# The first three output steps get an order of their own, a second projection bank, and step 0's turn and scores between the last rounds of the factorisation

## The chip, the cores and the metric

The kernel runs on one core of a Trainium2 chip. The metric is the time of one execution in device microseconds; before the change the median of three runs is 1039.09 us (1037.74 to 1043.40). TensorE (PE in the profile) multiplies matrices, VectorE (DVE), ScalarE (ACT) and GpSimd (POOL) work on elements, and SyncE (SP) issues most of the DMAs. Each engine takes its instructions in the order in which they were written; between engines only semaphores order the work.

## The reference, cut to what matters

8 sequences of 1024 tokens, 256 wide, go through a feed-forward with ternary weights (1024 wide, added at one half), a recurrent attention with 128-wide keys, queries and values, and the same feed-forward again:

```python
x = x + 0.5 * _L0_ffn_ref(_layernorm(x), W1, b1, W2, b2)
x = x + _L0_attn_ref(_layernorm(x), Wq, bq, Wk, bk, Wv, bv, Wo, bo)
x = x + 0.5 * _L0_ffn_ref(_layernorm(x), W1, b1, W2, b2)

def step(carry, qkv):                      # one token of the attention
    A, M = carry
    q, k, v = qkv
    s_t = jnp.sum(k * q, axis=-1, keepdims=True)
    u = k / (jnp.linalg.norm(k, axis=-1, keepdims=True) + EPS)
    Au = jnp.einsum('bij,bj->bi', A, u)
    denom = 1.0 + jnp.sum(u * Au, axis=-1, keepdims=True)
    A = A - jnp.einsum('bi,bj->bij', Au, Au) / denom[..., None]
    z = Au / denom
    M = M + jnp.einsum('bi,bj->bij', v, s_t * z)
    o = jnp.einsum('bij,bj->bi', M, q)
    return ((A, M), o)
```

## The kernel before, in words

The recurrence over single tokens is replaced by work on chunks of 128 tokens. There are 64 pairs of a sequence and a chunk. For each pair two 128 x 128 systems are factorised, all 64 at once: a leaf on VectorE eliminates a 32-wide block of all pairs in 128 lanes, and TensorE applies it to the other blocks with small 32 x 32 matmuls. The execution has three stages: the first feed-forward with the keys, the first factorisation `inv`, and then, in one block of code (`gram_solutions_outputs`), gram products, the second factorisation `ldl` and the outputs with the last feed-forward. The change is at the seam of the last two.

**The end of the factorisation.** The leaf of the last block (`leaf(3)`, L1158 to L1223) runs on VectorE alone. When its turned inverse diagonal is there (L1226), TensorE does the last right side in `done` (L1412): 64 small matrix products in four rounds, one for each bank of `works[0]`, and each round counts up `filled`. ScalarE copies 32 rows of each bank to `W` (L1320), VectorE copies each whole bank to `T` (L1249, `empty_half`) once all four rounds are over, and SyncE then sends the other rows from `T` to `W` by three DMAs (L1099, `keep_rows`). Ahead of the rounds VectorE has computed `s_over_d`, the scale of the values (L1842, L1846), and cleared `M` (L1848). The other PSUM tile, `works[1]`, is empty by then.

**The outputs.** `outputs_feed_forward` handles 512 tokens in each of 16 steps: four pairs, one chunk of four sequences. A step goes through these parts:

- `turn_z` (TensorE, L2063) turns four blocks of `W` into the bank `ps_s`; `copy_zT` (ScalarE, L2010) takes them out; `scores` (TensorE, L2069) multiplies them with the queries, again in `ps_s`; `mask` (VectorE, L1931) takes them out to `sc`.
- `scale_v` (GpSimd, L1879 and L1888) adds the bias to the loaded values and scales them to `vd`.
- `attend` (TensorE, L2082 and L2083) makes the attention's output in the bank `ps_o`; `copy_oT` (ScalarE, L2016) takes it out; `state` (TensorE, L2090) puts the chunk's contribution to the carried state into `ps_o`; `update` (VectorE, L1936) adds it to `M`. `attend` of the next step waits for `update`, since both use `ps_o`.
- `project_out` (TensorE, L2099) multiplies by `wo` in two halves, both in the bank `ps_r`; `residual` (VectorE, L1945) adds each half to x, which has got its bias on GpSimd (`add_bias`, L1894).
- `stats` (VectorE, L1951 to L1957), `rsqrt` (GpSimd, L1899 and L1902) and `normalise` (VectorE, L1965) are the layer norm. `high` (ScalarE, L2021) rounds the result to 16 bits, `split` (GpSimd, L1907) keeps what was rounded off, and `turn` (SyncE, L1862 and L1865) transposes both by DMA.
- `first_product` (TensorE, L2117), `gelu` (ScalarE, L2027 and L2028), `rest` (VectorE, L1973), `second_product` (TensorE, L2129) and `finish` (VectorE, L1980) are the feed-forward in eight slices; `store` writes the result.

The order is a software pipeline written out by hand. Every engine runs a loop over rounds n (`for n in range(NALL)`), and in round n it does the attention of step n, projection and statistics of step n-1, normalise, split and turn of step n-2, first product, gelu and rest of step n-3, second product of step n-4, with the parts placed between the eight slices f. In the first three rounds the feed-forward parts are absent and the same order is left with holes. In round 0 GpSimd runs its `scale_v(0)` ahead of the loop, and `scale_v(1)`, `copy_zT(1)` and `mask(1)` wait for the rows that SyncE sends (`rows_moved`), because the second buffers of `vd`, `zT` and `sc` are carved out of `T` where those rows lie.

PSUM has eight banks: `ps_s`, `ps_o`, `ps_r`, three of `ps_h` for the first product and two of `ps_y` for the second. `ps_h` and `ps_y` lie partly in `works[0]`, where the last rounds are, the first four in `works[1]`.

Of the kernel before, what the change touches and what calls it, by code (L numbers as in the profile page):

```python
# [860 lines left out]
def factorise(nc, ctx, name, m, c, a=None, places=None, keys=None):  # L861
# [277 lines left out]
    def vector(v):  # L1139
# [151 lines left out]
    def scalar(act):  # L1291
# [454 lines left out]
def outputs_feed_forward(nc, ctx, x1, dst, m, c, a, e):  # L1746
# [59 lines left out]

    NALL = NBLOCK + 6

    def on(n, what, *more):
# [45 lines left out]
    def sync(sp):  # L1855
        def turn(n):

            s = n % 2
            sp.wait_ge(xh_done, n + 1)
            if n > 1:  # L1860
                sp.wait_ge(h_done, FC * (n - 1))
            sp.dma_start_transpose(xTh[s][:].rearrange("p t d x -> p (t d) x"),  # L1862
                                   xh[:].rearrange("p t d -> p (t d)")).then_inc(turned[s], 16)
            sp.wait_ge(xl_done, n + 1)
            sp.dma_start_transpose(xTl[s][:].rearrange("p t d x -> p (t d) x"),  # L1865
                                   xl[:].rearrange("p t d -> p (t d)")).then_inc(turned[s], 16)

        for n in range(NALL):
            if 0 < n < NBLOCK - 1:
                load_v(sp, n + 1)  # L1870
            on(n - 2, turn)
            if 0 < n < NBLOCK - 1:
                load_x(sp, n + 1)

    def gpsimd(pool):
        def scale_v(n):
# [36 lines left out]

        pool.wait_ge(bv_in, 16)
        scale_v(0)
        pool.wait_ge(w_in, 32)
        for n in range(NALL):
            on(n - 2, split)
            on(n + 1, scale_v)
            on(n, add_bias)  # L1920
            on(n - 3, add_bias2)
            on(n - 1, rsqrt)

    def vector(v):
        def mask(n):
            v.wait_ge(s_done, n + 1)
            if n == 1:
                rows_moved(v)
            if n > 1:
                v.wait_ge(o_done, n - 1)  # L1930
            nc.vector.tensor_tensor(sc[n % 2], ps_s, c.causal[:].unsqueeze(1).to_broadcast(group), ALU.mult  # L1931
                                    ).then_inc(sc_done, 1)

        def update(n):
# [3 lines left out]
        def residual(n, half):  # L1938
            rows = slice(2 * half, 2 * half + 2)
            v.wait_ge(r_done, 2 * n + half + 1)  # L1940
            if half == 0:
                v.wait_ge(xb_done, n + 1)
                if n >= NX:
                    v.wait_ge(stored[n % 2], 16 * ((n - NX) // 2 + 1))
            nc.vector.tensor_tensor(x2[n % NX][:, rows], ps_r, x[n % 2][:, rows], ALU.add  # L1945
                                    ).then_inc(x2_done, 1)

        def stats(k):
            v.wait_ge(x2_done, 2 * (k + 1))
            for t in range(BT):  # L1950
                i = nc.vector.bn_stats(bn[:, t], x2[k % NX][:, t])  # L1951
            i.then_inc(bn_done, 1)
# [5 lines left out]
            i.then_inc(stats_done, 1)  # L1958

        def normalise(k):  # L1960
# [23 lines left out]
        v.wait_ge(s_done_all, 4)  # L1984
        for n in range(NALL):
            on(n - 2, normalise)
            for f in range(FC):
# [5 lines left out]
                if f == 2:  # L1993
                    on(n, mask)
                if f == 3:
# [7 lines left out]
    def scalar(act):  # L2003
        def copy_zT(n):
            act.wait_ge(z_done, n + 1)
            if n == 1:
                rows_moved(act)
            if n > 1:
                act.wait_ge(s_done, n - 1)
            nc.scalar.activation(zT[n % 2], ps_s, ACT.Copy).then_inc(zT_done, 1)  # L2010

        def copy_oT(n):
            act.wait_ge(o_done, n + 1)
            if n > 1:
# [23 lines left out]

        for n in range(NALL):
            for f in range(FC):  # L2040
                on(n - 3, gelu, f)
                if f == 0:
                    on(n - 2, high)
                    on(n, copy_zT)
                if f == 2:
# [6 lines left out]
    def tensor(pe):  # L2052
        def turn_z(n):
            wait(pe, sc_done, n)
            if n == 0:

                pe.wait_ge(e.stored, e.all_stored)
            if n < 4:
                pe.wait_ge(e.emptied, e.all_emptied - 3 + n)
            elif n % 4 == 0:  # L2060
                pe.wait_ge(e.rows_in[n // 4], 16)
            for k in range(GROUP):
                i = nc.tensor.transpose(ps_s[:, k], m.W[:, GROUP * n + k], c.ident[:])  # L2063
            i.then_inc(z_done, 1)

        def scores(n):
            pe.wait_ge(zT_done, n + 1)
            for k in range(GROUP):
                i = nc.tensor.matmul(ps_s[:, k], zT[n % 2][:, k], m.KK[:, GROUP * n + k], start=True, stop=True)  # L2069
            i.then_inc(s_done, 1)  # L2070

        def attend(n, half):
# [20 lines left out]
        def project_out(n, half):  # L2093
            if n == 0 and half == 0:
                pe.wait_ge(w_in, 32)
            pe.wait_ge(oT_done, n + 1)
            wait(pe, x2_done, 2 * n + half)
            for k in range(2):
                i = nc.tensor.matmul(ps_r[:, k], oT[n % 2][:, 2 * half + k], wo[:], start=True, stop=True)  # L2099
            i.then_inc(r_done, 1)  # L2100

        def first_product(k, f):
# [3 lines left out]
            if k == 0 and f == 0:  # L2106
                pe.wait_ge(e.half_emptied, 4)


# [23 lines left out]

        for n in range(NALL):
            for f in range(FC):
                on(n - 3, first_product, f)
                if f:
                    on(n - 4, second_product, (f - 1) // 2, (f - 1) % 2)
                if f == 0:
                    on(n, turn_z)  # L2140
                if f in (1, 3):
                    on(n - 1, project_out, f // 2)
                if f == 2:
                    on(n, scores)
                if f in (4, 5):
# [5 lines left out]
    o = Names()  # L2151
    e.early, e.early_vector = early, early_vector
    o.sync, o.vector, o.scalar, o.tensor, o.gpsimd = sync, vector, scalar, tensor, gpsimd
    return o

# [130 lines left out]
```

## Time and profile before

| | us |
|---|---|
| median of 3 runs | 1039.09 |
| profiled execution, its own time | 1042.48 |
| its span (first to last instruction) | 1040.4 |
| TensorE busy in the span | 920.8 (89%) |
| VectorE busy | 788.5 (76%) |
| ScalarE busy | 545.6 (52%) |
| GpSimd busy | 304.1 (29%) |
| mean granted TensorE clock (1 is full) | 0.944 |

The shares are means over stages with different limits: in the factorisations VectorE's leaf and TensorE take turns, in the feed-forwards TensorE is always busy. How long a stall near the seam is, and who ends it, is read from the timelines below. A timeline line gives start and duration in us, engine, line of the kernel, operation, output<-input, shapes and count, and in brackets the idle time of that engine before it and what ended it. Matmuls are pipelined: the next one starts before the duration of the one before is over. An f32 matmul of the program is two instructions.

### The profile page before, as it was taken

The page shows a single profiled execution, that of the slowest core. Times are in us where ns is not written, and L with a number is a line of the kernel's source. Part 1 is how long each engine was busy: PE and PEld are TensorE (multiplying, and loading weights), DVE is VectorE, ACT ScalarE, POOL GpSimd, SP SyncE. Part 2 cuts the span into 40 slices and gives each one's busy share as a digit, 9 for nine tenths or more (in the row PEclk, how much of TensorE's full clock was granted, in tenths as well). Part 3 has the DMA queues.
Part 4 walks back from the last instruction along what each step waited for, and adds up shares of the span by engine and source line. Part 5 has one row for each costly group of instructions (what it writes and reads, how often), then busy time and mean ns, then how long its engine had stood idle before and what let it go on. Part 6 is the DMA issues. An engine that isn't in the chain of part 4 may idle for free.

```text
span 1040.4 us, 28820 instructions
## 1 busy us (share of the span) xinstructions
PE 920.8 (89%) x11675; PEld 709.2 (68%) x11675; DVE 788.5 (76%) x2870; ACT 545.6 (52%) x1098; POOL 304.1 (29%) x256
## 2 busy tenths in 40 slices
PE   4799999999999697689898848767899999999998
PEld 1467777777786576577796646656677777777766
DVE  6778788787769999988598989694666666666663
ACT  5578788787855443223344321202555655665673
POOL 4354535445421000000000000004764464464340
PEclk9899999999999898879999868888999999999999
DMA  5344556647327553244600000583433344243131
GB/s 160 75 102 123 130 145 186 156 96 157 98 102 233 174 134 94 64 126 112 173 23 3 5 3 5 153 194 86 103 91 102 72 112 102 72 112 93 41 81 62
DMA packets 170648, 108.03 MB, mean 104 GB/s; under 512 B 79152, under 2 KB 163504, under 8 KB 169904
## 3 DMA queue, kind: packets, MB, share of 16 engines
q1 hardware_dynamic: 153616, 89.35, 34.1%
q10 hardware_dynamic: 16896, 16.78, 5.2%
q8 instruction: 96, 1.57, 0.6%
q14 instruction: 40, 0.33, 0.1%
HBM read 44.96 MB, written 37.75 MB: 79 GB/s over the span
## 4 chain that ended last, share of the span: by engine, by line
PE 35%; DVE 12%; issue 2%; POOL 1%; DMA 1%; ACT 0%; SPq 0%; POOLq 0%; DVEq 0%
PE ldl_work L2129 11%; PE ldl_work L2117 10%; DVE lane_matrix L1180 3%; DVE ldl_rank_one L1173 3%; PE ldl_work L2099 2%; PE ldl_work L1421 1%; PE ldl_work L2090 1%; PE ldl_work L2083 1%; PE ldl_work L2082 1%; PE ldl_work L1695 1%; PE ldl_work L2069 1%; PE ldl_work L1444 1%; DVE ldl_odd_row L1162 1%; DVE lane_rows L1206 1%; DVE ldl_lane_dinv L1167 1%
## 5 line engine op out<-in xcount | busy, mean ns | idle before, releaser
L447 DVE TENSOR_TENSOR ffn_h_rest<-ffn_ps_h,ffn_h_high 128x512 f16<-128x512 f32 x128 | 86.4, 685 | 55.2 <-ACT ffn_ps_h L632 54.7
L1879 POOL TENSOR_TENSOR T<-T,out_bv_rows 128x512 f32<-128x512 f32 x16 | 20.3, 1270 | 365.3 <-DMA out_bv_rows<-in_bqkv 365.3
L631 ACT ACTIVATE ffn_h_high<-ffn_ps_h,b_columns 128x512 f16<-128x512 f32 x128 | 87.9, 687 | 64.7 <-PE ffn_ps_h L713 64.2
L727 PE MATMUL ffn_ps_y<-w_ternary,ffn_h_high 128*128 128x256 f16 x512 | 118.5, 274 | 0.0
L727 PE MATMUL ffn_ps_y<-w_ternary,ffn_h_rest 128*128 128x256 f16 x512 | 118.4, 273 | 0.0
L2129 PE MATMUL ldl_work<-w_ternary,ldl_panels 128*128 128x256 f16 x512 | 118.2, 273 | 0.0
L713 PE MATMUL ffn_ps_h<-ffn_xT_high,w_ternary 128*128 128x512 f16 x256 | 98.5, 385 | 10.3 <-DVE ffn_h_rest L447 10.2
L713 PE MATMUL ffn_ps_h<-ffn_xT_rest,w_ternary 128*128 128x512 f16 x256 | 98.3, 384 | 0.0
L2117 PE MATMUL ldl_work<-out_xT_high,w_ternary 128*128 128x512 f16 x256 | 97.0, 379 | 0.0
L2117 PE MATMUL ldl_work<-out_xT_rest,w_ternary 128*128 128x512 f16 x256 | 97.0, 379 | 0.0
L632 ACT ACTIVATE ffn_ps_h<-ffn_ps_h,b_columns 128x512 f32<-128x512 f32 x128 | 84.1, 657 | 0.0
L2028 ACT ACTIVATE ldl_work<-ldl_work,b_columns 128x512 f32<-128x512 f32 x128 | 84.1, 657 | 0.0
L1973 DVE TENSOR_TENSOR ldl_panels<-ldl_work,ldl_right_side 128x512 f16<-128x512 f32 x64 | 44.2, 691 | 50.7 <-ACT ldl_work L2028 50.3
L1973 DVE TENSOR_TENSOR ldl_panels<-ldl_work,ldl_panel 128x512 f16<-128x512 f32 x64 | 44.2, 690 | 49.4 <-ACT ldl_work L2028 49.2
L2027 ACT ACTIVATE ldl_right_side<-ldl_work,b_columns 128x512 f16<-128x512 f32 x64 | 44.0, 688 | 55.8 <-PE ldl_work L2117 55.2
L2027 ACT ACTIVATE ldl_panel<-ldl_work,b_columns 128x512 f16<-128x512 f32 x64 | 44.1, 689 | 54.8 <-PE ldl_work L2117 54.4
L727 PEld LDWEIGHTS ffn_ps_y<-w_ternary,ffn_h_rest 128*128 128x128 f16 x512 | 50.3, 98 | 17.3 <-issue 0.3
L727 PEld LDWEIGHTS ffn_ps_y<-w_ternary,ffn_h_high 128*128 128x128 f16 x512 | 50.3, 98 | 17.2 <-issue 0.3
L2129 PEld LDWEIGHTS ldl_work<-w_ternary,ldl_panels 128*128 128x128 f16 x512 | 50.1, 98 | 17.0
L2129 PE MATMUL ldl_work<-w_ternary,ldl_panel 128*128 128x256 f16 x256 | 59.3, 273 | 0.0
L2129 PE MATMUL ldl_work<-w_ternary,ldl_right_side 128*128 128x256 f16 x256 | 58.9, 273 | 0.3 <-DVE ldl_panels L1973 0.3
L1180 DVE SCALAR_TENSOR_TENSOR lane_matrix<-inv_rank_one,inv_lane_dinv,lane_matrix 128x480 f32<-128x480 f32 (+14 forms) x120 | 55.4, 461 | 0.0
(222 smaller groups left out, 2350.4 us busy)
## 6 DMA issues: line engine op xcount, KB each, us to landing
ffn_x<-in_x SPq DMA_DIRECT2D x16, 512.0 KB, 4.4
x_scratch<-ffn_x_out ACTq DMA_DIRECT2D x16, 512.0 KB, 3.3
aT_scratch<-ffn_aT SPq DMA_DIRECT2D x16, 512.0 KB, 5.2
inv_aT<-aT_scratch SPq DMA_DIRECT2D x16, 512.0 KB, 5.2
T<-x_scratch SPq DMA_DIRECT2D x16, 512.0 KB, 3.8
uT_scratch<-ffn_uT SPq DMA_DIRECT2D x16, 256.0 KB, 5.1
inv_uT<-uT_scratch SPq DMA_DIRECT2D x16, 256.0 KB, 4.3
qT_scratch<-inv_qT SPq DMA_DIRECT2D x16, 256.0 KB, 3.8
```

The source lines that it names most:

```text
L447: nc.vector.tensor_tensor(hl[n % 2][:, f], ps_h[f % 3][:], hh[n % 2][:, f], ALU.subtract).then_inc(hl_done, 1)
L631: nc.scalar.activation(hh[n % 2][:, f], ps_h[f % 3][:], ACT.Gelu, bias=c.b1[:, f:f + 1])
L632: nc.scalar.activation(ps_h[f % 3][:], ps_h[f % 3][:], ACT.Gelu, bias=c.b1[:, f:f + 1]).then_inc(g_done, 1)
L713: ins = nc.tensor.matmul(ps_h[f % 3][:], c.w1[:, d, f * P:(f + 1) * P], part[s][:, :, d], start=(k == 0), stop=(k == 2 * DC - 1))
L727: ins = nc.tensor.matmul(ps_y[t % 2][:], part[n % 2][:, f, t * P:(t + 1) * P], c.w2[:, f], start=(f == 0 and part is hh), stop=(f == FC - ...
L1173: return note(nc.vector.tensor_tensor(prod[:, own + 1:], M[:, own + 1:, j:j + 1].to_broadcast(shape), R[:, j:j + 1, j + 1:W + j + 1].to_br ...
L1180: return note(nc.vector.scalar_tensor_tensor(out=M[:, own + 1:, window], in0=prod[:, own + 1:], scalar=dl[:, j:j + 1], in1=M[:, own + 1:, ...
L1973: nc.vector.tensor_tensor(hl[k % 2][:, f], ps_h[f % 3], hh[k % 2][:, f], ALU.subtract).then_inc(hl_done, 1)
L2027: nc.scalar.activation(hh[k % 2][:, f], ps_h[f % 3], ACT.Gelu, bias=c.b1[:, f:f + 1])
L2028: nc.scalar.activation(ps_h[f % 3], ps_h[f % 3], ACT.Gelu, bias=c.b1[:, f:f + 1]).then_inc(g_done, 1)
L2117: ins = nc.tensor.matmul(ps_h[f % 3], c.w1[:, d, f * P:(f + 1) * P], part[s][:, :, d], start=(j == 0), stop=(j == 2 * DC - 1))
L2129: ins = nc.tensor.matmul(ps_y[t % 2], part[k % 2][:, f, t * P:(t + 1) * P], c.w2[:, f], start=(f == 0 and part is hh), stop=(f == FC - 1 a ...
```

## The change

Outputs:

- Rounds 0 to 2 of all engines but SyncE's are written out in an order of their own (`BEGIN = 3`); the loop starts at round 3. SyncE's requests keep the order they had.
- Step 0's turn of W runs on TensorE after the second of the last four rounds of the factorisation, its scores after the third (`turn_first`, `score_first`, called in `done`). ScalarE's copy between them stands ahead of the third bank's copy, VectorE's mask ahead of the four bank copies.
- The second half of the projection of steps 0 and 1 goes to another bank, `ps_r2`, which is also the first of `ps_h`; the first product waits until these residuals are taken.
- The second buffers of `vd`, `zT` and `sc` move out of `T` into tiles that the factorisation has done with, so only `copy_oT(1)` still waits for the sent rows.
- GpSimd waits for `s_over_d` ahead of its first instruction, then alternates `scale_v` and `add_bias`; `rsqrt(0)` stands behind `scale_v(2)`.
- VectorE takes the statistics by halves, right behind each half of the residual, and does the split of step 0 itself (`split_first`), GpSimd the others.

```diff
@@ empty_half (VectorE), empty (ScalarE), done (TensorE) @@
+                e.mask_first(v)
                 v.wait_ge(filled, fill_number[NW, what] + 4)
...
+                    if b == 2:
+                        e.copy_first(act)
                     act.wait_ge(filled, fill_number[r, what] + b + 1)
...
                     i.then_inc(filled, 1)
+                    if n == 2 * NQ - 1:
+                        e.turn_first(pe)
+                    if n == 3 * NQ - 1:
+                        e.score_first(pe)
@@ outputs_feed_forward: places @@
-    places = {"v0": (0, 4), "vd": (8, 48), "zT": (12, 52), "sc": (16, 56), "oT": (20, 60), "M": (24, 28)}
+    places = {"v0": (0, 4), "vd": (8,), "zT": (12,), "sc": (16,), "oT": (20, 60), "M": (24, 28)}
...
+    lane = c.M[:].rearrange("p r x -> p (r x)")
+    for i, y in enumerate((zT, sc)):
+        y.append(lane[:, 512 * i:512 * i + 512].rearrange("p (k x) -> p k x", k=GROUP))
+    vd.append(c.lane_ident[:].rearrange("p r x -> p (r x)").rearrange("p (k x) -> p k x", k=GROUP))
...
+    ps_r2 = banks[3].rearrange("p (j a) x -> p j (a x)", j=2)
...
+    BEGIN = 3
+
+    def product_out(n, half):
+
+        return ps_r2 if half and n < BEGIN - 1 else ps_r
@@ sync @@
-        for n in range(NALL):
-            if 0 < n < NBLOCK - 1:
+        load_v(sp, 2)
+        load_x(sp, 2)
+        load_v(sp, 3)
+        turn(0)
+        load_x(sp, 3)
+        for n in range(BEGIN, NALL):
+            if n < NBLOCK - 1:
                 load_v(sp, n + 1)
@@ gpsimd: scale_v and the order @@
             pool.wait_ge(biased, n + 1)
-            if n == 0:
-                pool.wait_ge(s_done_all, 2)
-            if n == 1:
-                rows_moved(pool)
             if n > 1:
                 pool.wait_ge(m_done, n - 1)
...
         pool.wait_ge(bv_in, 16)
+        pool.wait_ge(s_done_all, 2)
         scale_v(0)
         pool.wait_ge(w_in, 32)
-        for n in range(NALL):
+        add_bias(0)
+        scale_v(1)
+        add_bias(1)
+        scale_v(2)
+        rsqrt(0)
+        add_bias(2)
+        scale_v(3)
+        rsqrt(1)
+        for n in range(BEGIN, NALL):
@@ vector: the order @@
+        def split_first():
+
+            v.wait_ge(xh_done, 1)
+            nc.vector.tensor_tensor(xl[:], xn, xh[:], ALU.subtract).then_inc(xl_done, 1)
...
         v.wait_ge(s_done_all, 4)
-        for n in range(NALL):
+        mask(v, 1)
+        for n in range(BEGIN - 1):
+            for half in range(2):
+                residual(n, half)
+                stats_half(n, half)
+            update(n)
+            aggregate(n)
+            if n == 0:
+                normalise(0)
+                mask(v, 2)
+                split_first()
+        for n in range(BEGIN, NALL):
@@ scalar: the order @@
-            if n == 1:
-                rows_moved(act)
...
+        def copy_oT(n):
+            act.wait_ge(o_done, n + 1)
             if n == 1:
                 rows_moved(act)
...
-        for n in range(NALL):
+        copy_zT(act, 1)
+        copy_oT(0)
+        copy_zT(act, 2)
+        copy_oT(1)
+        high(0)
+        copy_oT(2)
+        for n in range(BEGIN, NALL):
@@ tensor: project_out, first_product and the order @@
-            wait(pe, x2_done, 2 * n + half)
+            wait(pe, x2_done, 2 * n + half - (1 if n < BEGIN - 1 else 0))
...
                 pe.wait_ge(e.half_emptied, 4)
+                pe.wait_ge(x2_done, 2 * (BEGIN - 1))
...
-        for n in range(NALL):
+        for n in range(BEGIN):
+            if n + 1 < BEGIN:
+                turn_z(pe, n + 1)
+            attend(n, 0)
+            attend(n, 1)
+            if n + 1 < BEGIN:
+                scores(pe, n + 1)
+                project_out(n, 0)
+                project_out(n, 1)
+            state(n)
+        for n in range(BEGIN, NALL):
```

`turn_first`, `score_first`, `copy_first` and `mask_first` call `turn_z`, `scores`, `copy_zT` and `mask` for step 0; these four functions are moved out of the engines' own functions and are otherwise as before.

## Rows read from the trace of the kernel before

**Rows 1.** Table of stretches: us, busy us of each engine, granted clock, DMA share, GB/s.

```profile
706.60:720.00 13.40, 8.20 (x58) 6.88 (x55) 5.15 (x8) 2.38 (x4) 4.92 (x4) 0.95 0.34 78
...
720.00:734.00 14.00, 10.97 (x72) 9.49 (x71) 8.21 (x27) 2.74 (x4) 10.27 (x8) 0.92 0.50 97
...
734.00:755.00 21.00, 18.60 (x110) 12.26 (x110) 13.40 (x32) 15.61 (x26) 13.90 (x11) 1.00 0.41 106
...
755.00:780.00 25.00, 25.00 (x179) 18.84 (x178) 16.27 (x36) 14.38 (x24) 15.52 (x12) 1.00 0.37 89
```

**Rows 2.** Timeline of TensorE, last rounds to the first full round.

```profile
701.03 5.63 PE L1421 MATMUL ldl_work<-ldl_right_side,ldl_T_turned 32*32 32x128 f32 x128 [9.69 <-DVE ldl_dinv_turned L1226]
...
706.60 0.66 PE L2063 MATMUL ldl_work<-ident,W 128*128 128x128 f32 x4
...
714.20 1.03 PE L2099 MATMUL ldl_work<-out_wo,T 128*128 128x256 f32 x4
...
719.28 2.05 PE L2099 MATMUL ldl_work<-out_wo,T 128*128 128x256 f32 x4 [2.53 <-DVE lane_rows L1945]
...
730.30 0.49 PE L2082 MATMUL ldl_work<-T 128*128 128x128 f32 x2
...
733.04 1.16 PE L2090 MATMUL ldl_work<-T,W 128*128 128x128 f32 x8 [0.69 <-ACT T L2016]
...
734.03 0.38 PE L2117 MATMUL ldl_work<-out_xT_high,w_ternary 128*128 128x512 f16 x1
...
738.98 1.16 PE L2069 MATMUL ldl_work<-KK,T 128*128 128x128 f32 x8 [0.89 <-ACT T L2010]
```

**Rows 3.** Timeline of TensorE, end of the first full round.

```profile
748.84 1.16 PE L2090 MATMUL ldl_work<-T,W 128*128 128x128 f32 x8 [0.98 <-ACT T L2016]
```

**Rows 4.** Timeline of VectorE, leaf's end to the second statistics.

```profile
695.76 0.20 DVE L1200 TENSOR_TENSOR ldl_odd_product<-ldl_odd_row,lane_rows 128x33 f32<-128x33 f32 x1
...
698.95 1.16 DVE L1200 TENSOR_TENSOR ldl_odd_product<-ldl_odd_row,lane_rows 128x33 f32<-128x33 f32 x1
...
706.75 2.48 DVE L1249 COPY T<-ldl_work 128x512 f32<-128x512 f32 x4 [3.43 <-PE ldl_work L1421]
...
719.05 0.68 DVE L1931 TENSOR_TENSOR T<-ldl_work,causal 128x512 f32<-128x512 f32 x1
...
725.35 1.38 DVE L1965 TENSOR_SCALAR out_xn<-lane_rows,out_mean_var,out_rstd 128x256 f32<-128x256 f32 x4 [1.43 <-POOL out_rstd L1902]
...
731.14 1.41 DVE L1951 BATCH_NORM_STATS2 out_bn<-lane_rows 128x6 f32<-128x256 f32 x4
```

**Rows 5.** Timeline of GpSimd in the same stretch.

```profile
698.79 1.26 POOL L1879 TENSOR_TENSOR T<-T,out_bv_rows 128x512 f32<-128x512 f32 x1 [365.34 <-DMA out_bv_rows<-in_bqkv]
...
715.00 1.04 POOL L1888 TENSOR_TENSOR T<-T,out_s_over_d 128x512 f32<-128x512 f32 x1 [10.35 <-DMA W<-T]
...
716.00 2.34 POOL L1894 TENSOR_TENSOR T<-T,out_bo 128x1024 f32<-128x1024 f32 x1
...
718.30 1.27 POOL L1879 TENSOR_TENSOR T<-T,out_bv_rows 128x512 f32<-128x512 f32 x1
...
724.27 1.04 POOL L1902 TENSOR_TENSOR out_rstd<-out_var_eps,minus_half 128x4 f32<-128x4 f32 x1
...
727.89 2.13 POOL L1907 TENSOR_TENSOR out_xn_rest<-out_xn,out_xn_high 128x1024 f16<-128x1024 f32 x1 [2.58 <-ACT out_xn_high L2021]
```

**Rows 6.** Timeline of SyncE's DMA queue: the load of v for step 2.

```profile
711.09 1.14 SPq L1822 DMA_DIRECT2D T<-v_scratch  x1
```

**Rows 7.** DMA issues from 709 to 716 us: count, KB each, us to landing.

```profile
T<-v_scratch SPq DMA_DIRECT2D x1, 256.0 KB, 4.5
```

**Rows 8.** Groups by shape on VectorE, 0 to 300 us: count, busy us, mean ns.

```profile
L186 DVE SCALAR_TENSOR_TENSOR w_ternary<-w_raw,thresholds,KK 128x2048 f16<-128x2048 f32 x2 | 4.7, 2347 | 0.0
```

**Rows 9.** Table of stretches, two single microseconds, columns as in rows 1.

```profile
719.00:720.00 1.00, 0.72 (x2) 0.66 (x3) 0.73 (x2) 0.00 (x0) 0.92 (x2) 0.50 0.00 0
...
722.00:723.00 1.00, 1.00 (x10) 1.00 (x10) 0.97 (x4) 0.00 (x0) 1.00 (x1) 0.94 0.00 0
```

More of the change, by code:

```diff
@@ L1866, in turn @@
                                    xl[:].rearrange("p t d -> p (t d)")).then_inc(turned[s], 16)
-        for n in range(NALL):
-            if 0 < n < NBLOCK - 1:
+        load_v(sp, 2)
[5 more added lines that the diff above has]
+            if n < NBLOCK - 1:
                 load_v(sp, n + 1)
             on(n - 2, turn)
-            if 0 < n < NBLOCK - 1:
+            if n < NBLOCK - 1:
                 load_x(sp, n + 1)
@@ L1922, in gpsimd, with mask, copy_zT, turn_z @@
             on(n - 1, rsqrt)
-    def vector(v):
-        def mask(n):
-            v.wait_ge(s_done, n + 1)
-            if n == 1:
[L1928 to L1932, printed above, removed]
+    def mask(v, n):
+        v.wait_ge(s_done, n + 1)
+        if n > 1:
+            v.wait_ge(o_done, n - 1)
+        nc.vector.tensor_tensor(sc[n % 2], ps_s, c.causal[:].unsqueeze(1).to_broadcast(group), ALU.mult
+                                ).then_inc(sc_done, 1)
+    def copy_zT(act, n):
+        act.wait_ge(z_done, n + 1)
+        if n > 1:
+            act.wait_ge(s_done, n - 1)
+        nc.scalar.activation(zT[n % 2], ps_s, ACT.Copy).then_inc(zT_done, 1)
+    def turn_z(pe, n):
+        wait(pe, sc_done, n)
+        if n == 0:
+            pe.wait_ge(e.stored, e.all_stored)
+        if n < 4:
+            pe.wait_ge(e.emptied, e.all_emptied - 3 + n)
+        elif n % 4 == 0:
+            pe.wait_ge(e.rows_in[n // 4], 16)
+        for k in range(GROUP):
+            i = nc.tensor.transpose(ps_s[:, k], m.W[:, GROUP * n + k], c.ident[:])
+        i.then_inc(z_done, 1)
+    def scores(pe, n):
+        pe.wait_ge(zT_done, n + 1)
+        for k in range(GROUP):
+            i = nc.tensor.matmul(ps_s[:, k], zT[n % 2][:, k], m.KK[:, GROUP * n + k], start=True, stop=True)
+        i.then_inc(s_done, 1)
+    def turn_first(pe):
+        turn_z(pe, 0)
+    def score_first(pe):
+        scores(pe, 0)
+    def copy_first(act):
+        copy_zT(act, 0)
+    def mask_first(v):
+        mask(v, 0)
+    def vector(v):
         def update(n):
@@ L1944, in residual, with stats_half, aggregate @@
                     v.wait_ge(stored[n % 2], 16 * ((n - NX) // 2 + 1))
-            nc.vector.tensor_tensor(x2[n % NX][:, rows], ps_r, x[n % 2][:, rows], ALU.add
+            nc.vector.tensor_tensor(x2[n % NX][:, rows], product_out(n, half), x[n % 2][:, rows], ALU.add
                                     ).then_inc(x2_done, 1)
-        def stats(k):
-            v.wait_ge(x2_done, 2 * (k + 1))
-            for t in range(BT):
+        def stats_half(k, half):
+            v.wait_ge(x2_done, 2 * k + half + 1)
+            for t in (2 * half, 2 * half + 1):
                 i = nc.vector.bn_stats(bn[:, t], x2[k % NX][:, t])
-            i.then_inc(bn_done, 1)
+            if half:
+                i.then_inc(bn_done, 1)
+        def aggregate(k):
             v.wait_ge(bn_done, k + 1)
@@ L1958, in stats @@
             i.then_inc(stats_done, 1)
+        def stats(k):
+            stats_half(k, 0)
+            stats_half(k, 1)
+            aggregate(k)
+        def split_first():
+            v.wait_ge(xh_done, 1)
+            nc.vector.tensor_tensor(xl[:], xn, xh[:], ALU.subtract).then_inc(xl_done, 1)
         def normalise(k):
@@ L1984, in vector @@
         v.wait_ge(s_done_all, 4)
-        for n in range(NALL):
+        mask(v, 1)
[5 more added lines that the diff above has]
+            aggregate(n)
+            if n == 0:
+                normalise(0)
+                mask(v, 2)
+                split_first()
+        for n in range(BEGIN, NALL):
             on(n - 2, normalise)
@@ L1993, in vector @@
                 if f == 2:
-                    on(n, mask)
+                    if n < NBLOCK:
+                        mask(v, n)
                 if f == 3:
@@ L2003, in scalar @@
     def scalar(act):
-        def copy_zT(n):
-            act.wait_ge(z_done, n + 1)
+        def copy_oT(n):
+            act.wait_ge(o_done, n + 1)
             if n == 1:
                 rows_moved(act)
[L2008 to L2013, printed above, removed]
             if n > 1:
@@ L2043, in scalar @@
                     on(n - 2, high)
-                    on(n, copy_zT)
+                    if n < NBLOCK:
+                        copy_zT(act, n)
                 if f == 2:
@@ L2052, in tensor @@
     def tensor(pe):
[L2053 to L2070, printed above, removed]
         def attend(n, half):
@@ L2096, in project_out @@
             pe.wait_ge(oT_done, n + 1)
-            wait(pe, x2_done, 2 * n + half)
+            wait(pe, x2_done, 2 * n + half - (1 if n < BEGIN - 1 else 0))
             for k in range(2):
-                i = nc.tensor.matmul(ps_r[:, k], oT[n % 2][:, 2 * half + k], wo[:], start=True, stop=True)
+                i = nc.tensor.matmul(product_out(n, half)[:, k], oT[n % 2][:, 2 * half + k], wo[:], start=True, stop=True)
             i.then_inc(r_done, 1)
@@ L2138, in tensor @@
                     on(n - 4, second_product, (f - 1) // 2, (f - 1) % 2)
-                if f == 0:
-                    on(n, turn_z)
+                if f == 0 and n < NBLOCK:
+                    turn_z(pe, n)
                 if f in (1, 3):
                     on(n - 1, project_out, f // 2)
-                if f == 2:
-                    on(n, scores)
+                if f == 2 and n < NBLOCK:
+                    scores(pe, n)
                 if f in (4, 5):
@@ L2152, in outputs_feed_forward @@
     e.early, e.early_vector = early, early_vector
+    e.turn_first, e.score_first, e.copy_first, e.mask_first = turn_first, score_first, copy_first, mask_first
     o.sync, o.vector, o.scalar, o.tensor, o.gpsimd = sync, vector, scalar, tensor, gpsimd
```

## The prediction, made before the change was run

> **What bounds the kernel now.** I read the table of stretches first [rows 1], then TensorE's own timeline [rows 2, 3], then the timelines of VectorE and GpSimd and the DMA queue, which its gaps name [rows 4 to 7]. The reader is to see three things. From 755 us on TensorE is busy in every microsecond (25.00 of 25.00) at a clock of 1.00, so what the change saves has to be saved before that, and then it arrives at the end undiminished. From 706.6 to 734 it is busy 19.2 of 27.4 us, from 734 to 755 18.6 of 21: some 10 us of idle time in the start of the outputs, the only stretch that the change touches. And the gaps there are waits for other engines. So I follow two marks: S, the first product of the first feed-forward (734.03 [rows 2]), and the end of that round, where state(3) is issued (748.84 [rows 3]).
>
> What sets S before: GpSimd waits 10.35 us for the W rows (until 715.00), adds a bias (716.00 to 718.34), and only then can a residual be formed [rows 5]. The statistics end in the power of L1902, done at R = 724.27 + 1.04 = 725.31. From R the path is normalise (725.35 [rows 4]), high, zT copy, scores, mask, attend(2) at 730.30, state(2) at 733.04, S: S - R = 8.7.
>
> **Step A, GpSimd's first instruction moves behind s_over_d.** In the last factorisation L1200 takes 1.16 us where its like takes 0.20 [rows 4]; it starts 0.16 after GpSimd's bias (698.79, 1.26 long) and ends 0.06 after it [rows 5]. VectorE is the path there, for the four rounds wait for it [rows 2]. The new wait removes the meeting: -0.96, rounds from 700.07. Queued behind that wait are only GpSimd's own steps; the bias then starts at about 701.4 and vd(0) is there at 703.7, four us before its use. Bounds 0 and -0.96; I take all.
>
> **Step B, a turn and scores between the rounds.** TensorE gets 4 transposes and 8 matmuls of scores in front of the last round: 0.66 and 1.16 by their rows [rows 2], less some overlap, +1.5. The bounds are 1.3 (all at full clock) and 2.7 (all at half). ScalarE's zT copy lies beside the third round, the mask beside the fourth. VectorE's four copies (2.48 [rows 4]) wait for the last fill; the last one ended at 709.23 and now ends at 709.23 - 0.96 + 1.5 = 709.8. SyncE is queued behind it: it sends the W rows and then asks for v of step 2, at 711.09 before, at 711.65 now. That load landed 4.5 after its issue [rows 6, 7]: 716.15. Its other requests keep their order (x of step 2, v of step 3, transposes of step 0); x follows the residual at 713.7, and both land before 719.
>
> **Step C, steps 0 and 1 in their own order.** With scores(0) masked at 707.2, TensorE runs turn(1) 0.45, attend(0) 1.8, scores(1) 0.9 beside ScalarE's oT copy, both projections of step 0 from 710.4 (1.03 each, 0.87 apart), state(0) until 713.3. Two banks take the 2.53 idle us at 719.28 away [rows 2]. VectorE, from 711.5: residual 0.7, two statistics 0.75, residual, statistics, update 0.65, aggregate 0.4 (by the 0.69 of a 512-column operation and 1.41 for four statistics [rows 4]): done at 715.4. x has its bias by then, as GpSimd no longer waits for the W rows. But rsqrt(0) is queued behind scale_v(2), and this waits for the v that lands at 716.15: 1.27 + 1.04, then 0.3 + 1.04, gaps included [rows 5]: R = 719.8 instead of 725.31, 5.5 earlier. Bounds: 716.8, if v were no limit (715.4 + 1.35), and 721.0, with step B all at half clock. The wait for the W rows now stands at copy_oT(1); attend(1) ends near 717, the rows are there by 715.6.
>
> **Step D, from R to attend(2): this leg gets longer.** High and scores no longer stand in front of attend(2), but VectorE's new order does: normalise(0), mask(2), split_first, the two halves of step 1's residual with their statistics, and only then update(1), which frees ps_o for attend(2). xh is ready at R + 2.58 (727.89 - 725.31 [rows 5]). The split on VectorE is not in the trace: an operation with two SBUF operands over 2048 columns takes 2.35 there [rows 8], so 1.2 for 1024; on GpSimd it took 2.13. At R + 2.58 GpSimd is inside scale_v(3): add_bias(2) from R to R + 2.3, then the bias until R + 3.57. The L1200 row shows such an operation starting only when GpSimd's is nearly over, so I take the split as held until R + 3.45 and done at R + 4.66. The mask at 719.05 took its usual 0.68 inside a GpSimd bias (718.30, 1.27 long), but one of its operands is in PSUM. Bounds: R + 3.8 (not held) and R + 5.7 (held behind both of GpSimd's instructions). The rest is 0.7 + 0.75 + 0.7 + 0.75 + 0.65 = 3.55: update(1) at R + 8.2, attend(2) at R + 8.3 = 728.1.
>
> The Trainium skill, "SBUF — State Buffer", section "Who interferes with whom", says that a VectorE instruction with two SBUF inputs and a GpSimd instruction that reads SBUF exclude each other, and that the one issued first keeps the port for its whole length. By that rule the split is held as in the sum; without it the time would come 0.9 earlier. The trace agrees in both places: L1200 (1.16 beside 0.20) and the mask, which has one SBUF input.
>
> **Step E, attend(2) on a cold TensorE.** State(1) is over at about 720.6, and nothing that is queued can run until attend(2): 7.5 idle us. Before, 2.53 idle us ahead of 719.28 were followed by four matmuls in 2.05 where 1.03 is usual [rows 2]; the granted clock was 0.50 (1.2 GHz) in the 719th us and 0.94 in the 722nd [rows 9]. The rise came some 3 us after the restart. Warm, attend(2) to state(2) is 2.74, and state 0.99 (733.04 to 734.03). At half clock attend takes up to 2.0 more (2.74 less the 0.69 that state(2) waits for the copy [rows 2]), state 0.99 more. I take attend cold and state warm, +1.9: S = 728.1 + 2.74 + 1.9 + 0.99 = 733.7, against 734.03. Only 0.3 of the 5.5 is left. Bounds: 731.8 (warm) and 734.8 (both cold). The transposed xn is no limit: its split ends 9 us ahead of S, before it was 4 (727.89 + 2.13). Nor is the new wait for x2_done, which ends before update(1).
>
> **Step F, the first full round.** Before, scores(3) stands 0.89 behind the zT copy [rows 2], which was late because high(1) in front of it waited for normalise(1). Now normalise(1) ends near R + 11.5 = 731.3, before S, and ScalarE runs gelu, high and copy without a wait: -0.9 (bounds 0 and -0.9). The 0.98 ahead of state(3) [rows 3] stays, for it is behind ScalarE's gelus. From there everything moves as a block.
>
> **The sum.** 0.3 + 0.9 = 1.2 us earlier. The profiled execution took 1042.48 (span 1040.4), so it would be 1041.3; it lies 3.4 above the median of the runs, 1039.09, and what carries over is the difference: 1037.9.
>
> **The rivals.** (1) TensorE stays warm and the split is not held: 1.9 and 0.9 more, 1035.1. For it: idle gaps of 0.98 us left the clock at 1.00 [rows 1, 3]; against it: 7.5 us, and L1200. (2) R is set by the statistics, not by v: 3.0 more, 1034.9 alone, 1032 to 1033 with a part of (1). For it: v's 4.5 us contain a queue that may drain sooner; against it: it stands behind the same W rows. (3) The other side: VectorE's longer leg feeds the cold clock. Its place is attend(2). If GpSimd gets the port for both of its instructions (+1.05), TensorE idles still longer, and state(2) (+0.99) and the first two products of the round (0.87 each at full clock, +1.7) run at 1.2 GHz too: 3.8 above the forecast, 1041.7, slower than before. It decides as soon as S falls behind 734.9 (S before and the 0.9 of step F). For it: the leg is 8.3 where it was 5.0 (730.30 - 725.31); against it: it needs a clock that rises later than after 719.28. (4) The change does not do what it says: the lead at R is given back whole and normalise(1) is late again, 1039.1. Against it: the wait of 10.35 us is plainly gone.
>
> **How the numbers follow.** A measurement of this kernel can tell about 0.5%, 5.2 us, from no change: the limits are 1033.9 and 1044.3. Forecast, 1036.3 to 1039.5: 0.43. Rival 1: 0.2, a third of it beyond 1033.9. Rival 2: 0.18, nearly all beyond it, since an early R also leaves TensorE less time to cool. Rival 3: 0.13; rival 4: 0.06; a quarter of both beyond 1044.3. So faster 0.25, slower 0.05, no change that can be told 0.7. The range from 1033.0 to 1041.6 takes in the bounds of steps D to F, rival 1 and half of rivals 2 and 3.
>
> **What would show it.** A: L1200's last call at 0.20. B: the last copy of L1249's done near 709.8. C: the first rsqrt done near 719.8, behind a scale_v that a DMA released. D: a split on VectorE of about 2.1, its wait included. E: a clock of 0.50 at attend(2), S near 733.7. F: no idle time before scores(3). The prediction is wrong if R comes before 718, if the split takes 1.2, or if the clock is 1.00 at attend(2).

## The result and the profile after

The change made the kernel slower: 1043.6 us median against 1040.51 for the kernel before (20 runs of each), a ratio of 1.003 with a 95% interval of 1.0019 to 1.0041. The forecast was 1037.9, 1.2 us faster than the 1039.09 of the first three runs; the time came 3.1 us slower than the kernel before, outside the range, and on the other side.

The profiled execution took 1043.82 us (span 1041.8; before 1042.48 and 1040.4). T0, the start of the last rounds on TensorE, moves by microseconds from one execution to the next with what lies ahead of it (699.39 in this one, 697.99 to 701.76 in the variants below), so the marks below are counted from T0. R is the end of the power that ends rsqrt(0) on GpSimd, S the start of the first product of the first feed-forward, and state(3) the start of step 3's state products, at the end of the first full round. The forecast's column is its absolute marks less its own T0 of 700.07. (One profile below, that of the kernel where GpSimd waits for the split, is of a disturbed execution; its marks are left out of the sums.)

| us after T0 | before | forecast | after |
|---|---|---|---|
| VectorE's copies done | 8.20 | 9.73 | 10.57 |
| R | 24.28 | 19.73 | 20.69 |
| xn's high part (xh) ready, start of the split | 26.86 | 22.31 | 26.98 |
| attend(2) | 29.27 | 28.0 | 31.71 |
| S | 33.00 | 33.63 | 37.15 |
| state(3) | 47.81 | 47.54 | 50.83 |

TensorE's timeline after, answering [rows 2, 3] (start, duration, then the line, and in brackets the idle time before and what ended it):

```profile
699.39 3.64 PE L1424 MATMUL ldl_work<-ldl_right_side,ldl_T_turned 32*32 32x128 f32 x64 [9.44 <-DVE ldl_dinv_turned L1226]
702.96 1.11 PE L1974 MATMUL ldl_work<-ident,W 128*128 128x128 f32 x4
...
731.10 0.77 PE L2151 MATMUL ldl_work<-T 128*128 128x128 f32 x2 [10.21 <-DVE T L1998]
...
735.54 1.16 PE L2159 MATMUL ldl_work<-T,W 128*128 128x128 f32 x8 [0.69 <-ACT T L2097]
736.54 0.38 PE L2187 MATMUL ldl_work<-out_xT_high,w_ternary 128*128 128x512 f16 x1
...
740.43 1.08 PE L1980 MATMUL ldl_work<-KK,lane_matrix 128*128 128x128 f32 x8
...
750.22 1.16 PE L2159 MATMUL ldl_work<-lane_ident,W 128*128 128x128 f32 x8 [0.98 <-ACT T L2097]
```

The row to look at is attend(2): 10.21 us of idle TensorE, ended by VectorE's update (L1998). What VectorE did until then, answering [rows 4]:

```profile
698.26 0.20 DVE L1200 TENSOR_TENSOR ldl_odd_product<-ldl_odd_row,lane_rows 128x33 f32<-128x33 f32 x1
...
707.48 2.48 DVE L1250 COPY T<-ldl_work 128x512 f32<-128x512 f32 x4 [0.37 <-PE ldl_work L1424]
...
720.11 5.14 DVE L2040 TENSOR_SCALAR out_xn<-lane_rows,out_mean_var,out_rstd 128x256 f32<-128x256 f32 x4 [4.66 <-POOL out_rstd L1920]
...
726.37 1.23 DVE L2033 TENSOR_TENSOR out_xn_rest<-out_xn,out_xn_high 128x1024 f16<-128x1024 f32 x1 [0.52 <-ACT out_xn_high L2102]
...
730.28 0.67 DVE L1998 TENSOR_TENSOR T<-ldl_work,T 128x512 f32<-128x512 f32 x1
```

And GpSimd beside it, answering [rows 5]:

```profile
716.41 1.27 POOL L1901 TENSOR_TENSOR T<-T,out_bv_rows 128x512 f32<-128x512 f32 x1 [5.08 <-DMA T<-v_scratch]
...
719.04 1.04 POOL L1920 TENSOR_TENSOR out_rstd<-out_var_eps,minus_half 128x4 f32<-128x4 f32 x1
720.05 2.34 POOL L1912 TENSOR_TENSOR T<-T,out_bo 128x1024 f32<-128x1024 f32 x1
722.35 1.31 POOL L1901 TENSOR_TENSOR T<-T,out_bv_rows 128x512 f32<-128x512 f32 x1
723.74 1.04 POOL L1906 TENSOR_TENSOR lane_ident<-T,out_s_over_d 128x512 f32<-128x512 f32 x1
```

Normalise(0) (L2040) takes 5.14 us where it took 1.38 before [rows 4]. It starts with GpSimd's bias of x (L1912, 720.05) and ends (725.25) half a microsecond after GpSimd's third instruction (724.78). Its four pieces, by the trace's view of that line (durations in ns, shortest, median, longest; first and last start):

```profile
L2040 DVE TENSOR_SCALAR out_xn<-lane_rows,out_mean_var,out_rstd x4: 401/1272/2430, 720.1 to 724.8; 128x256 f32<-128x256 f32 x4
```

The first piece took 2430 and ended 0.15 us after the bias of x, the second 1347 and the third 1196 (each about as long as GpSimd's instruction beside it), and the last, with GpSimd idle, 401.

The table of stretches (columns as in [rows 1]) shows TensorE's clock, and that TensorE is busy throughout from 755 us, as before. From state(3) to the end of the span it takes 291.58 us (1041.8 less 750.22) where it took 291.56 (1040.4 less 748.84), so the loss arrives at the end whole.

```profile
732.00:733.00 1.00, 1.00 (x7) 1.00 (x6) 0.34 (x2) 0.00 (x0) 0.63 (x1) 0.50 1.08 363
...
735.00:736.00 1.00, 0.46 (x4) 0.46 (x5) 0.00 (x0) 0.49 (x1) 0.00 (x0) 0.89 0.00 0
736.00:737.00 1.00, 1.00 (x10) 0.75 (x9) 0.00 (x0) 0.00 (x0) 0.00 (x0) 1.00 0.00 0
...
755.00:780.00 25.00, 25.00 (x179) 18.73 (x177) 15.52 (x35) 15.34 (x25) 15.52 (x11) 1.00 0.40 95
```

### The profile page after: what moved, and what is told of

The parts are those of the page before. It is cut to its first block, busy times and chain, and to the rows that moved or that the text cites. A ratio compares the mean times of both kernels' runs of the same rounds, so it can differ in the third digit from the quotient of the medians.

```text
span 1041.8 us, 28814 instructions
## 1 busy us (share of the span) xinstructions
PE 922.3 (89%) x11675; PEld 712.3 (68%) x11675; DVE 792.6 (76%) x2871; ACT 545.4 (52%) x1098; POOL 302.2 (29%) x255
## 4 chain that ended last, share of the span: by engine, by line
PE 35%; DVE 8%; issue 3%; DMA 2%; SPq 1%; POOL 1%; ACT 1%; DVEq 0%; POOLq 0%; ACTq 0%
PE ldl_work L2199 11%; PE ldl_work L2187 10%; PE ldl_work L2168 2%; DVE lane_matrix L1180 2%; DVE ldl_rank_one L1173 2%; PE ldl_work L1424 1%; PE ldl_work L2151 1%; PE ldl_work L2152 1%; PE ldl_work L2159 1%; PE ldl_work L1702 1%; SPq L1099 1%; PE ldl_work L1438 1%; PE ldl_work L1980 1%; PE ldl_work L1451 1%; DMA W<-T 1%
```

## The experiments

The theory that came out of the profile, called "port" below: GpSimd's instructions hold something that VectorE's normalise needs, piece by piece. The rivals: the cold TensorE alone explains the loss; only the order of VectorE's steps does; only a long GpSimd instruction does; or the pieces wait for something else. All runs are measured against the kernel before on the same chip.

**GpSimd waits until VectorE's split is done** (the changed kernel, one wait more).

```diff
         rsqrt(0)
+        pool.wait_ge(xl_done, 1)
         add_bias(2)
```

> GpSimd waits for the split of step 0 ahead of add_bias(2). Theory port: normalise(0) took 5.14 us in the changed kernel because three GpSimd instructions (add_bias(2), scale_v(3)) held the port; without them it takes 1.4, the split 1.2, attend(2) comes 3.7 earlier (about 727.4), S at 732.8, the time falls by 3.7 us to a ratio of 0.999 to the kernel before. Rival leg: the longer order of VectorE and the cold clock alone are the loss, normalise was slow for a reason of its own (its operands, the statistics just written); then normalise stays near 5 and the time stays at 1.003.

Measured: 0.9986 (0.9969 to 1.0003). The loss of the change is gone. Normalise is back at its old length:

```profile
730.80 1.38 DVE L2041 TENSOR_SCALAR out_xn<-lane_rows,out_mean_var,out_rstd 128x256 f32<-128x256 f32 x4 [4.58 <-POOL out_rstd L1920]
```

**The update ahead of the split** (VectorE's order alone; GpSimd still runs beside normalise).

```diff
-            update(n)
+            if n == 0:
+                update(0)
             aggregate(n)
             if n == 0:
                 normalise(0)
                 mask(v, 2)
+                update(1)
                 split_first()
```

> VectorE does update(1) right behind mask(2), ahead of split_first, the rest as in the changed kernel. Theory port: normalise(0) stays at 5.1, but attend(2) no longer waits for split, residuals and statistics of step 1: it starts near 726.6, still cold, S near 732.0 (4.5 earlier), where the transposes of step 0 land almost at the same time; ratio 0.9987. Rival leg: the same order without any loss left, normalise back at 1.4 and S before 729. If attend(2) is not what S waits for, S stays at 736.5.

Measured: 0.9984 (0.9967 to 1.0001). Normalise still takes 5.14; what moved is the update, now right behind the mask, so S came 31.95 after T0 instead of 37.15. The hold is not gone, but it no longer costs time. With the run before, this says that the loss needs two things: the held normalise, and the update standing behind it with the split and the statistics in between. Taking away either brings the kernel back to the time before the change.

```profile
718.32 5.14 DVE L2040 TENSOR_SCALAR out_xn<-lane_rows,out_mean_var,out_rstd 128x256 f32<-128x256 f32 x4 [4.68 <-POOL out_rstd L1920]
...
723.98 0.68 DVE L1998 TENSOR_TENSOR T<-ldl_work,T 128x512 f32<-128x512 f32 x1
```

**TensorE kept warm** (44 products into a free bank while it waits; they are extra work and feed nothing).

```diff
             state(n)
+            if n == 1:
+                pe.wait_ge(e.half_emptied, 4)
+                for k in range(44):
+                    nc.tensor.matmul(ps_h[1], c.w1[:, 0, 0:P], c.w1[:, 0, 0:BLOCK], start=True, stop=True)
```

> 44 matmuls of 128x512 f16 into a bank that nobody reads keep TensorE at work between state(1) and attend(2) (about 9.5 of the 10.2 idle us). Theory: the granted clock is 1.00 at attend(2), attend(2) to state(2) takes 2.74 instead of 4.44, S 1.7 earlier, ratio 1.0014. Rival: the time of attend(2) is set by something else (its weights' loads, the copies), then the clock is 1.00 and S unchanged; or the added matmuls delay attend(2) and S comes later.

Measured: 1.001 (0.9997 to 1.0023). Attend(2) to state(2) takes 2.71 instead of 4.44, so the clock costs 1.7 us (1.9 in step E); but attend(2) comes as late as ever, 31.75 after T0 (31.71 in the changed kernel), and the kernel is still no faster than before. The clock is an effect of the late attend(2), and the smaller part of the loss: the hold of normalise is 5.14 less 1.38, 3.8 us.

```profile
721.98 9.66 PE L2217 MATMUL ldl_work<-w_ternary 128*128 128x512 f16 x44
732.38 0.46 PE L2151 MATMUL ldl_work<-T 128*128 128x128 f32 x2 [0.74 <-DVE T L1998]
...
735.09 1.16 PE L2159 MATMUL ldl_work<-T,W 128*128 128x128 f32 x8 [0.69 <-ACT T L2097]
```

**GpSimd gives way throughout** (rsqrt ahead of scale_v, two waits, and the update behind the split).

```diff
-        scale_v(2)
         rsqrt(0)
+        pool.wait_ge(xn_done, 1)
+        scale_v(2)
         add_bias(2)
-        scale_v(3)
         rsqrt(1)
+        pool.wait_ge(xn_done, 2)
+        scale_v(3)
...
-            update(n)
+            if n == 0:
+                update(0)
...
                 split_first()
+                update(1)
```

> rsqrt(0) stands ahead of scale_v(2); GpSimd then waits for normalise(0) before scale_v(2), add_bias(2), rsqrt(1), and for normalise(1) before scale_v(3); VectorE does update(1) behind split_first. Theory port plus leg: R at 716.9, normalise 1.4, split held behind one half of scale_v(2) until about 720.8, attend(2) near 721.9 on a warm TensorE, S near 725.5, state(3) near 739.3: 11 us less than the changed kernel, ratio 0.9925. Rival: another wait takes over at once (transposes of step 0, the load of v): S not before 729, ratio above 0.996.

Measured: 0.9899 (0.9878 to 0.992), 1029.93 us median: faster than both kernels. R comes 17.18 after T0, normalise takes 1.38, the split 1.32, and TensorE waits 0.88 for attend(2) instead of 10.21; its granted clock is 1.00 from 714 to 728.

```profile
715.21 1.38 DVE L2042 TENSOR_SCALAR out_xn<-lane_rows,out_mean_var,out_rstd 128x256 f32<-128x256 f32 x4 [1.44 <-POOL out_rstd L1920]
...
717.72 1.32 DVE L2035 TENSOR_TENSOR out_xn_rest<-out_xn,out_xn_high 128x1024 f16<-128x1024 f32 x1 [0.45 <-ACT out_xn_high L2106]
```

Here it is GpSimd that pays: its multiplication, issued 0.3 after the split, takes 1.90 where 1.04 is usual, and nobody waits for that (GpSimd itself is idle for 0.96 soon after, until the next statistics are there).

```profile
718.03 1.90 POOL L1906 TENSOR_TENSOR T<-T,out_s_over_d 128x512 f32<-128x512 f32 x1
```

**GpSimd gives way to normalise, and meets the split** (does step D's hold of the split exist?).

```diff
         rsqrt(0)
+        pool.wait_ge(xn_done, 1)
         add_bias(2)
```

> The changed kernel with one wait more: GpSimd lets normalise(0) finish before its bias of x of step 2, but not the split of xn behind it. Theory (VectorE's normalise and its split each need what GpSimd's additions hold): normalise takes 1.4 (5.14 in the changed kernel), the bias of x starts at its end and runs until R + 3.75, and the split, ready at R + 2.6, is held until that bias is over: its row shows 2.0 to 2.4 and attend(2) comes 8.4 to 8.7 after R (11.0 in the changed kernel). Ratio to the kernel before 1.0007. Rival (only normalise with its four pieces is hurt; a split with two inputs isn't): split 1.23, attend(2) 7.3 after R as in the run where GpSimd waited for both, ratio 0.999.

Measured: 1.0009 (0.9993 to 1.0024); attend(2) 8.42 after R (730.90 - 722.48). The split is held as step D had it: it takes 2.38 (2.08 from xh to its end in the sum) and ends 1.1 after GpSimd's bias of x (723.97 to 726.32).

```profile
722.51 1.38 DVE L2041 TENSOR_SCALAR out_xn<-lane_rows,out_mean_var,out_rstd 128x256 f32<-128x256 f32 x4 [4.66 <-POOL out_rstd L1920]
...
725.02 2.38 DVE L2034 TENSOR_TENSOR out_xn_rest<-out_xn,out_xn_high 128x1024 f16<-128x1024 f32 x1 [0.52 <-ACT out_xn_high L2103]
```

In turn it holds GpSimd's next instruction, whose usual length is 1.27:

```profile
723.97 2.35 POOL L1912 TENSOR_TENSOR T<-T,out_bo 128x1024 f32<-128x1024 f32 x1 [1.50 <-DVE out_xn L2041]
726.28 2.25 POOL L1901 TENSOR_TENSOR T<-T,out_bv_rows 128x512 f32<-128x512 f32 x1
```

**Rsqrt ahead of scale_v, with no waits** (is the order alone what helps?).

```diff
-        scale_v(2)
         rsqrt(0)
+        scale_v(2)
         add_bias(2)
```

> The changed kernel with rsqrt(0) moved ahead of scale_v(2) on GpSimd, without any wait that makes GpSimd give way. R no longer stands behind v of step 2: R - T0 = 17.2 (T0: start of the last rounds), 20.7 in the changed kernel. v lands at T0 + 17.0, so scale_v(2) now starts together with normalise(0). Theory (pieces of normalise slip in between GpSimd's instructions, whichever these are): normalise takes 4.5 to 5.4 again, now beside scale_v(2) and add_bias(2); S - T0 = 33 to 34, 3.5 less than in the changed kernel, ratio 0.9996. Rival (only the long bias of x does it): normalise at most 3, ratio 0.9975 or less. If the order alone were what made the run with waits fast, 0.990.

Measured: 1.0008 (0.9991 to 1.0024). R comes 17.12 after T0, 3.6 earlier than in the changed kernel, but S only 1.7 earlier. Normalise takes 6.10 now, because scale_v(2) starts 0.06 ahead of it and four GpSimd instructions run beside its four pieces; another 0.9 goes to TensorE, which stayed at half clock longer (last section) and loses 0.9 more between S and state(3).

```profile
715.27 6.10 DVE L2040 TENSOR_SCALAR out_xn<-lane_rows,out_mean_var,out_rstd 128x256 f32<-128x256 f32 x4 [1.43 <-POOL out_rstd L1920]
```

So every instruction in GpSimd's queue counts, and not the long bias alone. S - T0 was 35.41, over the 33 to 34 expected; normalise is 0.7 to 1.6 over what I gave it. Order without giving way is not what made the fast kernel fast.

**The fast kernel without step B** (turn and scores of step 0 behind the rounds again, and with them ScalarE's copy and VectorE's mask of step 0).

```diff
-                e.mask_first(v)
...
-                    if b == 2:
-                        e.copy_first(act)
...
-                    if n == 2 * NQ - 1:
-                        e.turn_first(pe)
-                    if n == 3 * NQ - 1:
-                        e.score_first(pe)
...
+        turn_z(pe, 0)
+        scores(pe, 0)
         for n in range(BEGIN):
```

> The run in which GpSimd gives way (0.9899), with step B undone: turn and scores of step 0 stand behind the last rounds again, as in the kernel before. The rounds end 1.5 earlier, but turn, copy, scores and mask stand in the path, some 3.3: attend(0) 1.8 later, counted from the start of the rounds (9.9 where 8.2 was measured). Theory (step B is worth what it saves): ratio 0.9916, up to 0.994 if TensorE cools while it waits. Rival (what is put between the rounds costs as much as it saves): 0.9885 to 0.990.

Measured: 0.9933 (0.9912 to 0.9954) where the kernel with step B had 0.9899. Attend(0) comes 9.61 after T0 instead of 8.17, S 27.39 instead of 25.81: step B is worth 1.6 us by the trace, net of what it costs in the rounds. (The two ratios differ by twice that, but their intervals touch.) The part of the change that puts work between the rounds was sound.

**Xn of the first feed-forward in PSUM** (nothing waits more, no order changes).

```diff
+    xn_of = [e.works[0][:, 0:8].rearrange("p (t a) x -> p t (a x)", t=BT), xn]
...
-                i = nc.vector.tensor_scalar(xn[:, t], x2[k % NX][:, t], ...
+                i = nc.vector.tensor_scalar(xn_of[min(k, 1)][:, t], x2[k % NX][:, t], ...
```

(The copy to the high part and the split read it from there.)

> The changed kernel with xn of the first feed-forward in PSUM (two free banks) and not in SBUF; no wait and no order is changed, GpSimd runs beside normalise(0) as in the changed kernel. Theory (VectorE and GpSimd share a way to SBUF, and normalise from SBUF to SBUF needs it): with PSUM as its output normalise takes 1.4 to 1.7 beside a bias of x of the usual 2.34, the split has one SBUF input and takes 1.2, attend(2) 7.3 to 7.9 after R (11.0 in the changed kernel), ratio 0.9988. Rival (what GpSimd does beside slows VectorE or its writes in general, or the pieces wait for something else): normalise 5.1 and ratio 1.003.

Measured: 0.9997 (0.9982 to 1.0013); S - T0 33.66. Beside the very same GpSimd instruction normalise takes 1.89, its four pieces 536 to 547 ns each, none held, and the bias of x takes its usual 2.35:

```profile
720.11 1.89 DVE L2041 TENSOR_SCALAR ldl_work<-lane_rows,out_mean_var,out_rstd 128x256 f32<-128x256 f32 x4 [4.66 <-POOL out_rstd L1921]
```

```profile
720.05 2.35 POOL L1913 TENSOR_TENSOR T<-T,out_bo 128x1024 f32<-128x1024 f32 x1
```

So GpSimd's activity as such does not hold VectorE, and the pieces wait for no semaphore, as none was changed. With SBUF at both ends normalise is held, with PSUM at one end it isn't. (A piece takes some 0.14 us more here than the 401 ns of a piece with SBUF at both ends and GpSimd idle; no run tells whether that is PSUM's price or GpSimd's. Nor does this run tell whether it is the reads or the writes of SBUF that meet.) Attend(2) comes 7.73 after R, in the expected 7.3 to 7.9.

**Do the traces add up to the times?** Difference of state(3) - T0 from before, less 0.96 for the leaf (step A, which lies ahead of T0), as a share of 1040:

| kernel | S - T0 | state(3) - T0 | from before | ratio so | ratio measured |
|---|---|---|---|---|---|
| before | 33.00 | 47.81 | | | |
| changed | 37.15 | 50.83 | +2.06 | 1.0020 | 1.0030 |
| update early | 31.95 | 45.62 | -3.15 | 0.9970 | 0.9984 |
| kept warm | 35.45 | 49.13 | +0.36 | 1.0003 | 1.0010 |
| gives way | 25.81 | 39.49 | -9.28 | 0.9911 | 0.9899 |
| split beside | 34.43 | 48.11 | -0.66 | 0.9994 | 1.0009 |
| rsqrt ahead | 35.41 | 49.97 | +1.20 | 1.0012 | 1.0008 |
| without step B | 27.39 | 41.07 | -7.70 | 0.9926 | 0.9933 |
| xn in PSUM | 33.66 | 47.33 | -1.44 | 0.9986 | 0.9997 |

Each lies inside its interval. Behind the stretch nothing differs: from state(3) to the end of the span, the nine profiled executions of this table take 291.5 to 291.6 us. Six of the eight measured ratios lie 0.0007 to 0.0015 above the sum, some 1 us; whether that lies ahead of T0 or is the spread between executions, no run tells.

## Why the prediction was wrong, step by step

**A held.** L1200's last call takes 0.20 where it took 1.16 [rows 4].

**B was mis-sized.** The copies end 2.37 later after T0 than before; the sum took 1.5 of bounds from 1.3 to 2.7. The rounds run at half clock at first (0.50 until 704), and the turn, priced at 0.66 from a row at full clock [rows 2], took 1.11 at 702.96. The absolute end, 709.96, lies close to the forecast's 709.8 only because T0 came 0.7 earlier in this execution than the forecast had it.

**C held, with B's error in it.** R is set by v of step 2, as forecast: the first instruction of scale_v(2) is released by that DMA, 4.6 after its issue on SyncE (4.5 in [rows 7]):

```profile
711.82 1.13 SPq L1839 DMA_DIRECT2D T<-v_scratch  x1
```

R comes 20.69 after T0, the forecast was 19.73; 0.84 of the 0.96 is the later end of the copies.

**D is the step that failed, at its first term.** "xh is ready at R + 2.58" was taken from a row where normalise takes 1.38 [rows 4] and GpSimd is idle until the split [rows 5]. In the new order GpSimd has three instructions standing behind the power that releases normalise; the step counted them against the split and not against normalise. Normalise took 5.14, and xh was ready at R + 6.29: 3.71 over. The second term fell the other way: the split was not held, for by then GpSimd was through (724.78), and took 1.23 instead of 2.08, which gives back 0.85. A split of 1.2 was one of the prediction's own signs of being wrong. The last term, 3.55 of VectorE's work and 0.1 up to attend(2), measured 3.50. Together attend(2) stands at R + 11.02 instead of R + 8.3; the split ended at R + 7.52, beyond the step's upper bound of R + 5.7.

The hold itself was in the prediction, and "gives way to normalise, meets the split" shows it at the split with nearly the size that was worked out (2.38 for 2.08). What was missed is who else needs the port: I looked only at operations with two SBUF inputs. Two rows of the kernel before, of a line that I passed over for its neighbour [rows 8], showed the other kind: the same tensor_scalar from SBUF to SBUF, 1.29 us with GpSimd idle and 4.64 beside it.

```profile
12.85 1.29 DVE L181 TENSOR_SCALAR KK<-w_raw,thresholds 128x2048 f32<-128x2048 f32 x1
...
24.51 4.64 DVE L181 TENSOR_SCALAR KK<-w_raw,thresholds 128x2048 f32<-128x2048 f32 x1
```

```profile
24.07 2.12 POOL L545 TENSOR_TENSOR ffn_xn_rest<-ffn_xn,ffn_xn_high 128x1024 f16<-128x1024 f32 x1 [4.08 <-ACT ffn_xn_high L625]
26.12 1.80 POOL L212 MEMSET lane_rows<- 128x2048 f32 x1
27.87 0.20 POOL L213 MEMSET ones_at<- 128x127 f32 x1
```

The slow one ends at 29.15; less its own 1.29 that is 27.86, just when GpSimd's second long instruction is over. The Trainium skill, "SBUF — State Buffer", section "Who interferes with whom", names tensor_scalar among the operations that can, where their operands allow it, take the pair of ports that VectorE shares with GpSimd, beside the two-input operations that I drew on. The trace agrees: L181's 4.64 here, normalise's 5.14 after, and its 1.89 with PSUM at one end.

**E held.** TensorE was idle for 10.21 (7.5 in the sum, the rest is D's), the clock at attend(2) was 0.50, and attend(2) to state(2) took 4.44 (forecast 4.64); state and the first products ran at full clock.

**F held.** Scores(3) at 740.43 has no idle time in front, and S to state(3) takes 13.68 instead of 14.81: 1.13 gained, 0.9 forecast.

The sum after T0: B and C 0.96, D 2.72, E -0.2, together S 3.5 later than forecast, of which F gives back 0.2: state(3) 3.3 later. Between the forecast, 1.2 faster, and the measured 3.1 slower lie 4.3; the other 1.0 is not explained by these marks, whose own 2.1 slower lies at the lower edge of the measured interval (2.0 to 4.3). Rival 3, the other side, had the place (attend(2)), the point from which it decides (S behind 734.9; it was 736.54) and nearly the price (2.6 over the median of before; 3.1 measured). Its mechanism was half right: GpSimd did get the port, but normalise paid and not the split, and state(2) and the first products of the round ran at full clock (at half clock they ran in the kernel with rsqrt ahead). At 0.13 it had too little: the forecast's S lay only 1.2 ahead of that point, and a held normalise counted toward it as much as a held split.

## What to carry to other kernels

When an engine's steps are moved, price each at what runs beside it in its new place, not at its duration in the old one: look through the whole trace for a slow example of the same operation, and see what GpSimd did then. A small operation in several pieces can pay once per piece, because GpSimd's next instruction goes in after each. Where a VectorE step is what the other engines wait for, as normalise is here, let GpSimd wait for it, or give it PSUM at one end: GpSimd's own delays of about 1 us cost nothing here, since GpSimd was idle for 0.96 and 1.49 soon after them.

## What the hardware did that was not expected

A normalise of four pieces that needs 1.38 us alone took 5.14 and 6.10 beside a full GpSimd queue, one piece for each GpSimd instruction, while the bias of x beside it kept its 2.34 (2.40 beside the 6.10). The holder changes with who is first: the split made GpSimd's 1.04 into 1.90, and its 1.27 into 2.25.

TensorE's clock did not come back a fixed time after the restart. In the changed kernel attend(2) restarts at 731.10 after 10.21 idle us and the clock is up in the 735th; in the kernel with rsqrt ahead it restarts at 727.23 after 7.95 idle us, and the clock is 0.50 until 736, so that state(2) takes 2.07 and the first products 0.63. Why one took some 4 us and the other some 9 is open.

```profile
735.00:736.00 1.00, 1.00 (x6) 0.80 (x5) 0.00 (x0) 0.52 (x1) 0.00 (x0) 0.50 0.00 0
736.00:737.00 1.00, 1.00 (x6) 0.44 (x5) 0.24 (x1) 1.00 (x3) 0.00 (x0) 0.76 0.00 0
```
